# Group loops of a two-layer decoder: written out as straight programs on all five engines

**Trace summary.** The page is one execution under the profiler, slowest core; times in us unless marked ns, Lnnn a source line. Parts: engine busy times, 40 slices in busy tenths (PEclk is TensorE's granted clock), DMA queues, the critical chain, the costliest instruction groups (busy, mean ns, idle before and its releaser), DMA issues.

```text
span 2938.3 us, 77336 instructions
## 1 busy us (share of the span) xinstructions
PE 2518.6 (86%) x32496; PEld 1594.8 (54%) x32496; DVE 1813.1 (62%) x4229; ACT 1354.0 (46%) x2339; POOL 587.5 (20%) x583
## 2 busy tenths in 40 slices
PE   6989998899888972689889889888989988988995
PEld 3655565566665552355555555555555555555553
DVE  3676667676667662446656665665666666666554
ACT  2444444444444431354544444554544555544451
POOL 1133222222223321221120121111111112012010
PEclk9999999999999985799999999999999999999996
DMA  1000000000000000000000000000000000000000
GB/s 65 11 9 13 9 9 9 9 9 9 10 13 9 9 30 15 4 5 1 9 9 2 9 9 9 2 9 9 1 9 9 1 9 9 2 9 9 5 1 8
DMA packets 29218, 28.63 MB, mean 10 GB/s; under 512 B 1240, under 2 KB 26080, under 8 KB 28512
## 3 DMA queue, kind: packets, MB, share of 16 engines
q1 hardware_dynamic: 28896, 23.47, 2.6%
HBM read 19.27 MB, written 4.19 MB: 8 GB/s over the span
## 4 chain that ended last, share of the span: by engine, by line
PE 57%; DVE 22%; ACT 14%; issue 6%; POOL 0%; DMA 0%; SPq 0%; DVEq 0%; ACTq 0%; POOLq 0%
PE pa L714 5%; PE pa L767 4%; PE pe L808 4%; PE pa L411 3%; PE pc L735 3%; PE pa L428 3%; PE pc L687 3%; PE pb L748 3%; PE pc L417 3%; PE pc L447 3%; PE pb L503 2%; DVE small L1584 2%; DVE small L1531 2%; PE pc L667 2%; DVE y L1668 2%
## 5 line engine op out<-in xcount | busy, mean ns | idle before, releaser
L1338 POOL TENSOR_TENSOR sq<-kt 128x512 f32<-128x512 f32 x128 | 133.4, 1042 | 731.9 <-ACT kt L1088 581.9
L714 PE MATMUL pa<-wts,vblk 128*128 128x512 f32 x512 | 251.7, 615 | 25.3 <-ACT va L1103 25.3
L1255 POOL TENSOR_TENSOR va<-va,small 128x1024 f32<-128x1024 f32 x64 | 121.8, 1902 | 646.3 <-DVE small L1422 646.3
L1613 DVE TENSOR_TENSOR st<-pc,small 128x1024 f32<-128x1024 f32 x128 | 155.9, 1218 | 109.3 <-PE pc L735 93.3
L1668 DVE SCALAR_TENSOR_TENSOR y<-pe,small,y 128x128 f32<-128x128 f32 x448 | 157.1, 351 | 91.9 <-PE pe L808 78.3
L1109 ACT ACTIVATE st<-st,small 128x1024 f32<-128x1024 f32 x128 | 146.9, 1148 | 125.1 <-DVE st L1613 125.1
L808 PE MATMUL pe<-wts,tx 128*128 128x512 f32 x256 | 149.4, 666 | 45.7 <-ACT kq L1046 22.9
L714 PEld LDWEIGHTS pa<-wts,vblk 128*128 128x128 f32 x512 | 91.4, 191 | 150.5 <-issue 98.0
L1103 ACT ACTIVATE va<-pa 128x1024 f32<-128x1024 f32 x128 | 130.9, 1023 | 89.1 <-PE pa L714 89.1
L735 PEld LDWEIGHTS pc<-qt,kt 64*64 64x64 f32 x8192 | 131.6, 135 | 72.6 <-issue 72.6
L941 ACT ACTIVATE st<-st 128x1024 f32<-128x1024 f32 x64 | 67.6, 1057 | 218.3 <-DVE st L1414 218.3
(11 more groups left out here) (232 smaller groups left out, 5446.2 us busy)
## 6 DMA issues: line engine op xcount, KB each, us to landing
x_in<-x SPq DMA_DIRECT2D x16, 256.0 KB, 2.8
c_in<-ctx_t SPq DMA_DIRECT2D x16, 256.0 KB, 2.8
c_in<-ctx SPq DMA_DIRECT2D x16, 256.0 KB, 2.8
out<-zx SPq DMA_DIRECT2D x16, 256.0 KB, 2.4
wts<-weights_a SPq DMA_DIRECT2D x2, 1024.0 KB, 9.2
wts<-weights_b SPq DMA_DIRECT2D x1, 2048.0 KB
wts<-weights_a SPq DMA_DIRECT2D x1, 969.0 KB
wts<-weights_b SPq DMA_DIRECT2D x1, 807.5 KB
```

Of the source, the lines that this page charges most:

```text
L714: last = pe.matmul(pa[:, 512 * h:512 * h + 512], kvt[:, b, :], w("yv", 512 * h, 512 * h + 512), start=True, stop=True)
L1613: dve.tensor_tensor(st[:, b % 2, :].rearrange("p (e a n) -> p e a n", e=2, n=S), pc[:, :].rearrange("p (e a n) -> p e a n", e=2, n=S), by_ ...
```

**Starting point.**

| what | value |
|---|---|
| device time, median of 3 | 2927.21 us |
| profiled execution, its own time | 2940.12 us |
| span of the profiled execution | 2938.3 us |
| mean granted TensorE clock | 0.957 |
| TensorE matmuls busy | 2518.6 us (86%) x32496 |
| VectorE / ScalarE / GpSimd busy | 1813.1 / 1354.0 / 587.5 us |
| instructions in the span | 77336 |
| instruction queues, bytes moved | 5.05 MB and 0.11 MB |
| chain that ended last | PE 57%, DVE 22%, ACT 14%, issue 6% |
| TensorE idle before L411 that the profile puts to "issue" | 13.9 us, 8 times |

**Computes.**

```python
# layer 0
attn:  normed = x * rsqrt(mean(x*x) + eps); qkv = normed @ W_qkv.T      # 16 heads of 64
       attn = softmax(where(causal, -inf, q @ k.T), axis=-2); z = attn @ v; z @ W_o.T
xattn: 16 heads of 8, keys and values from ctx, softmax, @ Wo
ffn:   xn = layernorm(x); w_q = clip(round(weight / beta), -1, 1)
       gamma = max(abs(xn)) over the whole tensor                       # needs every group
       y = clip(xn * 128 / gamma) @ w_q * (gamma * beta / 128)
# layer 1
attn:  latent = x @ W_basis.T; att = softmax(causal(latent @ latent.T)); (att @ v) @ W_o
xattn: keys and values from concat(layernorm(ctx), layernorm(x)); q, k normalised per head
ffn:   8 experts, the two best gates mixed
```

**Modification.** Every group loop of SyncE, TensorE, ScalarE, GpSimd and VectorE becomes a Python loop: the body is emitted 14 times (16 for SyncE's first loop) with constants in place of values from the loop's register. Two semaphores that were only incremented, before some of the waits, go. The order of the work on each engine stays.

```diff
-        act_own, dve_own, pool_own, pool_hold, pe_hold = [
-            stack.enter_context(nc.semaphore(n)) for n in ("act_own", "dve_own", "pool_own", "pool_hold", "pe_hold")]
+        act_own, dve_own, pool_own = [
+            stack.enter_context(nc.semaphore(n)) for n in ("act_own", "dve_own", "pool_own")]
@@ SyncE
-            with sp.Fori(0, G) as g:
+            for g in range(G):
...
-            with sp.Fori(1, G - 1) as g:
+            for g in range(1, G - 1):
@@ TensorE: attend, scores_x, scores_y (GpSimd: five such places with pool_hold)
-                    pe.sem_inc(pe_hold, 1)
@@ TensorE stage A (ScalarE, GpSimd, VectorE alike)
-            with pe.Fori(1, G - 1) as g:
+            for g in range(1, G - 1):
                 pass_a(g + 1, g, g - 1)
```

More of the change, by code:

```diff
@@ L1024, in _ @@
             pass_a(1, 0, None)
-            with act.Fori(1, G - 1) as g:
+            for g in range(1, G - 1):
                 pass_a(g + 1, g, g - 1)
@@ L1261, in ffn_input @@
                     pool.wait_ge(peak_kept.sem, peak_kept.at(x, 1))
-                    pool.sem_inc(pool_hold, 1)
                     pool.tensor_copy(state[:, bass.ds(x * GT, GT)], flat(x2))
@@ L1286, in _ @@
             pass_a(1, 0, None)
-            with pool.Fori(1, G - 1) as g:
+            for g in range(1, G - 1):
                 pass_a(g + 1, g, g - 1)
@@ L1490, in _ @@
             pass_a(1, 0, None)
-            with dve.Fori(1, G - 1) as g:
+            for g in range(1, G - 1):
                 pass_a(g + 1, g, g - 1)
```

**Effect.** Change in run time: -0.99%.

The changed kernel takes 2900.85 us (median of 4 runs, 2897.81 to 2904.05) against 2928.28 us (4 runs) for the kernel before on the same chip: 27.4 us less, a ratio of 0.9901 (95% interval 0.9873 to 0.9928). Lines of the changed kernel are numbered 2 to 7 lower: L764, L685, L665, L673, L1533 and L1577 are L767, L687, L667, L675, L1540 and L1584 of before.

A forecast was written before the change was run, and what follows sets the result against it. TensorE was taken to bound both stages, with short trips through VectorE and ScalarE on the chain. Savings of 17 + 4 + 1 = 22 us off 2927.2 us gave 2905 us, range 2890 to 2916 us.

The forecast's parts named there:

- In stage B, 1.31 us in each of 13 jumps, 17 us: TensorE's jump back after the output projection: 12.11 us to the query turn over a jump, 10.80 us without, saving 17 us.
- In stage A, ScalarE's jump, 0.3 us in each of 13, 4 us: ScalarE's jump between its last reciprocal root and first eviction lies on the chain: about 0.3 us, 13 times, 4 us.
- Register work on the chain, 1 us: Dropping work on loop register values along the chain may give 1 us more.
- waits on register values leave no gap in a pass: Inside a pass, waits on register values leave no gap in the chain that the written-out passes lack.
- The sum: Stage B jumps 17 us, stage A jumps 4 us and register work 1 us: 22 us off 2927.2 us.
- Instruction traffic does not grow: Loop bodies are already fetched anew each pass: 5.05 MB for 77336 instructions, 65 bytes for each one executed.
- The stall of 2 us a pass on the small engines, 2961 us: Rival: straight code fetched worse, one 2 us chain stall in each of 28 middle passes; slower by over 0.2%: chance 0.05.

**Why the prediction was right.**

The kernel was forecast at 2905 us and took 2900.85 us. **The main cause is TensorE's jump back in stage B.** At the end of each pass TensorE stood still for about 2 us with nothing to wait for. With TensorE's loops alone written out the kernel took 2914.24 us against 2929.81 us, 15.6 us less; with its loops kept and one hint instruction ahead of the jump, 2913.90 us, 15.9 us less. With all other engines' loops written out and TensorE's kept, the 13 idles stayed and only 7.1 us were gained.

What the jump costs is the fetch of the code it leads to, since the hint removes it and leaves the branch and the registers. The instruction queue bears this out: with the loops TensorE's queue made 308 fetches, straight 257, and the 51 between them are about two for each of 26 jumps. (That the queue is TensorE's is seen from its count: it fell to 258 with TensorE's loops alone straight and stayed at 308 with all others straight.) At each of the 13 jumps of stage B in the kernel before, one fetch starts 0.3 to 0.9 us before the last matmul of the pass ends and takes 0.9 to 1.4 us, and TensorE resumes 1.6 to 1.8 us after it has ended, so the idle is the longer the later that fetch ends. With the hint a fetch stands at the same place and no idle follows. What code a fetch holds, the trace does not say. The Trainium skill ("Runtime: NRT & Kernel Launch", section "Instruction fetch mechanics") says that code is refilled in blocks of 16 KiB and that a taken branch to a block outside the window has to wait for its fetch. The trace agrees on both: 4.21 MB in 257 fetches is 16.4 KB each, and the wait is 1.7 to 2.3 us.

Point by point:

- *In stage B, 1.31 us in each of 13 jumps, 17 us.* Held. The undisturbed pass (full clock throughout) is 104.53 us with TensorE straight, that is with its loops written out, against 105.75 us: 1.22 us each, 15.9 us in all. The reading that mattered was that of the gap of 2 us only 1.3 us would come back, since VectorE's normalisation and its queue hold the query sum. The kernel before showed it, by a pass entered without a jump.
- *In stage A, ScalarE's jump, 0.3 us in each of 13, 4 us.* This step fell. The first query eviction does start 0.36 us earlier, but the key projection behind it then waits for VectorE's key eviction and is 0.05 us earlier. The undisturbed pass is 65.6 us in both kernels. An engine a third of a microsecond behind the chain was not looked for.
- *Register work on the chain, 1 us.* This term was mis-sized. From 104.53 us with TensorE straight to 103.98 us with all straight is 0.55 us in each of 14 middle passes, 7.7 us. With ScalarE's loops also written out the pass was 104.40 us, so 0.13 us of it is ScalarE's and 0.42 us is VectorE's, perhaps with GpSimd's and SyncE's; as passes entered with and without a jump took the same, it is work inside the pass. The forecast said that waits on register values leave no gap in a pass. That is true of TensorE (103.9 us for a pass that kept its register work alone, entered without a jump), but VectorE's operations stand closer together without them: 2.11 us for four scalings in place of 2.38 us. The written-out passes that were compared do not have the same mix of work, so they could not show this.
- *The sum.* 13 times 1.77 us (105.75 - 103.98) plus the first middle pass's 0.55 us is 24 us, against 22 forecast and 27.4 timed (26.3 in a repeat on another chip with the two unused semaphores kept). The errors, 4 us too much in stage A, 1 us too much at TensorE's jump and 7 us too little for the register work, partly cancelled; to that extent the closeness is luck. The last 3 to 4 us are inside the interval of the measured gain (21 to 37 us).
- *Instruction traffic does not grow.* Right in the sum, 5.16 MB to 4.74 MB, but the reason holds for TensorE alone. The other engines' queue moved 0.11 MB with loops and 0.53 MB without: their bodies had been kept, not fetched anew. The straight code cost them no visible time, as 14 passes of 104.0 us show.
- *The stall of 2 us a pass on the small engines, 2961 us.* It did not occur.

The 42.6 us between the two profiled spans are not the effect. About 24 us of them is. The rest goes with stretches of half clock in the profiled run of the kernel before: nearly 9 us in stage B (five of 1.6 to 1.8 us), and 10.5 us in stage A and ahead of its first group, where the undisturbed pass is the same in both. Why that run had five in stage B and the changed kernel none is open. Two of the five stand right behind the idle at the jump, which the change removes, and three behind the wait for ScalarE of 1.70 us, which is 1.50 us in the changed kernel; so some of the 9 us may be the change's as well. Kernels with a straight VectorE had none among the middle passes of stage B in three profiles, but neither did the one with only TensorE and ScalarE straight.

**What to carry to other kernels.**

Where an engine's loop body is large, look ahead of the first instruction of each round for an idle time that the profile puts to nothing, and read its price at a place where the same two pieces of code meet without a jump; only what no second engine takes back will come out. A prefetch hint on the one engine that bounds the stage brought 15.9 us of 27, with the loops kept; most of the rest came with constants in place of register values on the engines that feed it. Judge by undisturbed rounds of the trace rather than by the whole span, which here moved by more from run to run than one of these effects.

**What the runs showed of the hardware.**

Inside the stages TensorE's clock falls to half now and then, for about 3 us in stage B and 3 to 10 us in stage A, just as work resumes behind an idle time of 1.7 us or more, in all these kernels. Windows of the kernel with TensorE alone straight: us, busy time and instructions of the engines, granted clock, DMA share, GB/s.

```profile
1806.30:1808.00 1.70, 0.04 (x1) 0.05 (x1) 1.70 (x6) 1.56 (x4) 0.00 (x0) 1.00 0.00 0
1808.00:1811.20 3.20, 3.20 (x6) 0.94 (x6) 2.63 (x8) 0.94 (x1) 0.00 (x0) 0.57 0.02 5
```

The engine was idle for 1.70 us, and the next four matmuls took 3.30 us, which take 1.98 us at the full 2.4 GHz level; the pass took 106.1 us in place of 104.5, 1.6 us more. The same idle of 1.70 us stands in every pass, and most have no fall behind it, so the idle alone does not decide it. Nor does its length: with TensorE's loops alone kept, idles of 1.7 to 2.0 us stand at the 13 jumps of stage B, and no fall follows in these passes. These stretches go with the spread of the runs: the kernel before took 2920.8 us at a mean clock of 0.964 and 2939.5 us at 0.957.

The hint did more than hide the fetch: with it TensorE's queue made 179 fetches, fewer than straight code needs (257). Nearly all of that is stage A. Its fetches from 215 to 1075 us, 13 passes, in the kernel before, the changed one and the one with the hint:

```profile
q8 instruction: 114, 1.87, 0.9%
q8 instruction: 93, 1.52, 0.7%
q8 instruction: 9, 0.15, 0.1%
```

A straight pass takes about 7 fetches, so with the hint TensorE kept nearly the whole body of stage A, some 115 KB, from one pass to the next; without it the body was fetched anew each time. In stage B, from 1415 to 2790 us, where a straight pass takes about 9, the counts are 141, 118 and 130: there the hint saves the idle and hardly a fetch. That was not expected, and how much an engine keeps was not tried.
